# A grouped feed-forward stage: token lists held in SBUF, weights loaded by expert

### Which function is being tuned?

```python
# 6250 nodes, 100000 edges taken both ways, and self-loops; D=256, H=512, E=64 experts, top 2, CAP=1024
h = feats * rsqrt(deg_out)[:, None]
m = segment_sum(h[src], dst) * rsqrt(deg_in)[:, None]
x = m @ W_gc + b_gc + feats @ W_res + b_res
vals, idx = top_k(x @ Wg + bg, 2)
gates = softmax(vals)
# each token goes to its two experts, at most CAP tokens to one
h1 = gelu(einsum('ecd,edh->ech', h, w1) + b1[:, None, :])
h2 = einsum('ech,ehd->ecd', h1, w2) + b2[:, None, :]
core = sum over the token's two experts of gate * h2
y = x + core
y = batch_norm(y) * gamma + beta
return layer_norm(feats + y)
```

### Which lines change?

The lists have a layout that lets one load bring all of them into SBUF (1 MB, 64 rows of 16 bytes in each partition). VectorE copies the three words of a tile from there into one of eight slots (`kept`), five tiles ahead, in its own loop, after it has waited until the scatter that used the slot is done. SyncE no longer goes by tiles: it loads the weights of experts 0 and 1 before the lists, those of 2 to 7 right behind, and then those of expert e when expert e - 8 is done. The seven loads of x are put one behind each eight experts. The first layer's biases are loaded and turned before the last block is routed. Register values come from one packed table of tiles, and ScalarE reads its value ahead of the copy of the turned tile. Placing a block on VectorE has three small operations more.

```diff
+            def load_weights(e, s):
+                sp.dma_start(w1s[:, s, :, :], w1[ds(e, 1), :, :].rearrange("e (k p) h -> p (e k) h", p=P)).then_inc(w_in[s], 16)
+                sp.dma_start(w2s[:, s, :, :], w2[ds(e, 1), :, :].rearrange("e (k p) d -> p (e k) d", p=P)).then_inc(w_in[s], 16)
+                sp.dma_start(b2s[:, s, :], b2[ds(e, 1), :].to_broadcast([P, D])).then_inc(w_in[s], 16)
+            sp.wait_ge(summed, NB + 2)
             for s in range(2):
-                sp.wait_ge(x_out[s], x_out_total(s))
-            sp.wait_ge(tiles_ready, 1)
+                load_weights(s, s)
             for s in range(2):
                 sp.wait_ge(list_out[s], 16 * list_out_total(s))
+            sp.dma_start(lists_s[:, :, :].rearrange("p r c -> p (r c)"), lists.rearrange("(p r) c -> p (r c)", p=P)).then_inc(list_in, 16)
+            sp.wait_ge(tiles_ready, 1)
             last = sp.value_load(last_i[0:1, 0:1], min_val=1, max_val=TMAX)
-            with sp.Fori(0, TLOOP // RING) as i:
-                with sp.If(i * RING < last + 1):
-                    for s in range(RING):
-                        t = i * RING + s
-                        with sp.If(t < last + 1):
-                            code = sp.value_load(tile_i[0:1, 0, ds(t, 1)], min_val=0, max_val=(8 * NEXP * RING) - 1)
-                            e = sp.snap((code >> CE) & (NEXP - 1))
-                            j = sp.snap((code >> CJ) & (CAP // P - 1))
-                            ws = sp.snap(code & (RING - 1))
-                            sent, used, at = sp.to_reg(i * 16 + 16), sp.to_reg(t + 1), sp.snap(e * LROWS + j * P)
-                            sp.wait_ge(tiles_ready, 1)
-                            sp.wait_ge(y_out[s], sent)
-                            sp.wait_ge(tile_done, used)
-                            sp.dma_start(lt[:, s, :], lists[ds(at, P), :]).then_inc(list_in[s], 16)
-                            with sp.If(j == 0):
-                                sp.dma_start(w1s[:, ds(ws, 1), :, :].rearrange("p s k h -> p (s k) h"),
-                                             w1[ds(e, 1), :, :].rearrange("e (k p) h -> p (e k) h", p=P)).then_inc(w_in[s], 16)
-                                sp.dma_start(w2s[:, ds(ws, 1), :, :].rearrange("p s k d -> p (s k) d"),
-                                             w2[ds(e, 1), :, :].rearrange("e (k p) d -> p (e k) d", p=P)).then_inc(w_in[s], 16)
-                                sp.dma_start(b2s[:, ds(ws, 1), :].rearrange("p s d -> p (s d)"),
-                                             b2[ds(e, 1), :].to_broadcast([P, D])).then_inc(w_in[s], 16)
-                            with sp.Else():
-                                sp.sem_inc(w_in[s], 48)
-                for h, pieces in enumerate((range(0, NPC // 2), range(NPC // 2, NPC))):
-                    with sp.If(i == h + 1):
-                        for j in pieces:
-                            sp.dma_start(F[:, j * BLK7:(j + 1) * BLK7, :], blocks(xtab, j * BLK7, BLK7)).then_inc(x_in, 16)
+            for s in range(2, RING):
+                load_weights(s, s)
+            for s in range(RING - 2):
+                sp.wait_ge(w_in[s], 48)
+                sp.sem_inc(w_landed, 1)
+            with sp.Fori(1, NEXP // RING) as i:
+                for s in range(RING):
+                    e = i * RING + s
+                    freed = sp.value_load(ends_i[0:1, ds(e - RING, 1)], min_val=2, max_val=2 + TMAX)
+                    landed = sp.to_reg((i + (0 if s < 2 else 1)) * 48)
+                    sp.wait_ge(tiles_ready, 1)
+                    sp.wait_ge(y_ready, freed)
+                    load_weights(e, s)
+                    sp.wait_ge(tiles_ready, 1)
+                    sp.wait_ge(w_in[(s - 2) % RING], landed)
+                    sp.sem_inc(w_landed, 1)
+                sp.dma_start(F[:, ds((i - 1) * BLK7, BLK7), :], xtab[ds((i - 1) * (BLK7 * P), BLK7 * P), :].rearrange("(b p) d -> p b d", p=P)).then_inc(x_in, 16)
+            for s in range(RING - 2, RING):
+                sp.wait_ge(w_in[s], NEXP // RING * 48)
+                sp.sem_inc(w_landed, 1)
...
-            def fetch(t, i, s):
+            def fetch(t, s):
                 with pool.If(t < last + 1):
-                    listed, turned = pool.to_reg(i * 16 + 16), pool.to_reg(t + 1)
+                    turned = pool.to_reg(t + 1)
                     pool.wait_ge(tiles_ready, 1)
-                    pool.wait_ge(list_in[s % RING], listed)
+                    pool.wait_ge(lists_kept, turned)
                     pool.wait_ge(tx_done, turned)
-                    pool.indirect_dma_start(xg[:, s % RING, :], None, xtab, bass.IndirectOffsetOnAxis(ap=lt[:, s % RING, 0:1], axis=0)
...
-                            pool.indirect_dma_start(ytab, bass.IndirectOffsetOnAxis(ap=lt[:, s, 1:2], axis=0), yo[:, s, :], None,
+                            pool.indirect_dma_start(ytab, bass.IndirectOffsetOnAxis(ap=kept[:, s, 1:2], axis=0), yo[:, s, :], None,
...
+            act.wait_ge(built, NB * BPB + OHB)
+            act.dma_start(b1_s, b1).then_inc(b1_in, 16)
             turn_x(NPAIR - 1, 2)
             gate_exp(NPAIR - 1, (NPAIR - 1) % 2, 2)
+            act.wait_ge(b1_turned, 1)
+            nc.scalar.copy(b1T[:, :, :], bank[0][:, 0:HK * NEXP].rearrange("p (k e) -> p k e", k=HK)).then_inc(b1_ready, 1)
             turn_x(NPAIR, 1)
             gate_exp(NPAIR, NPAIR % 2, 1)
 
-            act.dma_start(b1_s, b1).then_inc(b1_in, 16)
-            act.wait_ge(b1_turned, 1)
-            nc.scalar.copy(b1T[:, :, :], bank[7][:, 0:HK * NEXP].rearrange("p (k e) -> p k e", k=HK)).then_inc(b1_ready, 1)
...
-            def gelu(t, s):
-                code = act.value_load(tile_i[0:1, 0, ds(t, 1)], min_val=0, max_val=(8 * NEXP * RING) - 1)
-                e = act.snap((code >> CE) & (NEXP - 1))
+            def expert_before(t):
+                return act.snap(act.value_load(tile_i[0:1, 0, ds(t, 1)], min_val=0, max_val=((XMAX + 1) << 2 * EB) - 1) & (NEXP - 1))
+            def gelu(t, s, e):
                 act.wait_ge(tile_done, t + (RING - 1))
                 act.wait_ge(b1_ready, 1)
                 act.wait_ge(h_done, t + 3)
@@ -826,11 +835,12 @@
                     for s in range(1, RING + 1):
                         t = i * RING + s
                         with act.If(t < last):
+                            e = expert_before(t)
                             turned(t + 1, s + 1)
-                            gelu(t - 1, s - 1)
+                            gelu(t - 1, s - 1, e)
                         with act.Else():
                             with act.If(t < last + 1):
-                                gelu(t - 1, s - 1)
+                                gelu(t - 1, s - 1, expert_before(t))
...
+            pe.wait_ge(b1_in, 16)
+            for k in range(HK):
+                m = pe.transpose(bank[0][:, k * NEXP:(k + 1) * NEXP], b1_s[:, k * P:(k + 1) * P], ident[0:NEXP, 0:NEXP])
+            m.then_inc(b1_turned, 1)
...
+            def slot_before(t):
+                return pe.snap(pe.value_load(tile_i[0:1, 0, ds(t, 1)], min_val=0, max_val=((XMAX + 1) << 2 * EB) - 1) & (RING - 1))
+            def layer1(t, s):
...
-            def tiles_from(i, s, slots):
+            def tiles_from(i, s):
                 t = i * RING + s
                 with pe.If(t < last):
-                    ws, ws_before = slots or parts_of(pe.snap(next_code, min_val=0, max_val=RING * RING - 1))
                     turn(t + 1, i + (s + 1) // RING, (s + 1) % RING)
-                    layer1(t, i + s // RING, s % RING)
+                    layer1(t, s % RING)
+                    layer2(t - 1, s - 1, slot_before(t))
                     if s < RING:
-                        following = slots_of(t + 1)
-                    else:
-                        pe.reg_mov(next_code, pe.value_load(tile_i[0:1, 1, ds(t + 1, 1)], min_val=0, max_val=RING * RING - 1))
-                    layer2(t - 1, s - 1, ws_before)
-                    if s < RING:
-                        tiles_from(i, s + 1, following)
+                        tiles_from(i, s + 1)
                 with pe.Else():
                     with pe.If(t < last + 1):
-                        ws, ws_before = slots or parts_of(pe.snap(next_code, min_val=0, max_val=RING * RING - 1))
-                        layer2(t - 1, s - 1, ws_before)
+                        layer2(t - 1, s - 1, slot_before(t))
...
-                dve.scalar_tensor_tensor(slot_f[:, 0:nb], expert[:, s, 0:nb], float(LROWS), rank[:, 0:nb], ALU.mult, ALU.add)
+                dve.tensor_copy(rank_i[:, 0:nb], rank[:, 0:nb])
+                dve.scalar_tensor_tensor(slot_f[:, 0:nb], expert[:, s, 0:nb], TPE * P / NSLOT, rank[:, 0:nb], ALU.mult, ALU.add)
+                dve.drain()
+                dve.tensor_scalar(deep[:, 0:nb], rank_i[:, 0:nb], P.bit_length() - 1, None, ALU.logical_shift_right)
                 dve.wait_ge(egap_ready, j + 1)
```

(113 more changed lines are left out.)

5 lines of the change are left out of this document (removed).

### What did one profiled run look like?

How to read it: one execution, slowest core, us unless ns; L and a number is a source line. 1 busy time by engine, 2 the same in 40 slices (tenths; PEclk the granted TensorE clock), 3 DMA queues, 4 the chain that set the end, 5 groups by cost and what they waited for, 6 DMA issues and landing times.

```text
span 1706.0 us, 43623 instructions
## 1 busy us (share of the span) xinstructions
PE 1490.9 (87%) x11580; PEld 1254.7 (74%) x11581; DVE 1090.5 (64%) x2369; ACT 692.7 (41%) x1579; POOL 507.8 (30%) x449
## 2 busy tenths in 40 slices
PE   5697675999999999999999993989999999999342
PEld 4576564888888888888888882877888888888242
DVE  7797989778878778787787863323333333333685
ACT  1356537443444444444444440333333333333247
POOL 1747610011211212112111122444555555454000
PEclk9898776999999999999999996999999999999665
DMA  8201327000000000000000002687767666765754
GB/s 260 93 24 43 99 100 259 14 26 13 13 25 12 25 12 13 25 12 25 12 13 25 12 16 85 209 253 221 226 210 221 207 202 192 227 199 164 287 170 151
DMA packets 163728, 187.47 MB, mean 110 GB/s; under 512 B 33877, under 2 KB 131960, under 8 KB 163523
## 3 DMA queue, kind: packets, MB, share of 16 engines
q1 hardware_dynamic: 143666, 149.93, 27.6%
q0 software_dynamic: 18144, 35.99, 6.9%
q10 hardware_dynamic: 1872, 1.02, 0.2%
HBM read 140.63 MB, written 51.34 MB: 113 GB/s over the span
## 4 chain that ended last, share of the span: by engine, by line
PE 73%; DVE 7%; ACT 4%; issue 4%; POOL 4%; DMA 3%; SPq 2%; DVEq 2%; ACTq 1%; POOLq 0%
PE banks L1012 33%; PE banks L1131 13%; PE banks L1122 12%; PE banks L1000 9%; DVE work L1227 2%; PE banks L1104 2%; POOL work L561 2%; POOL work L566 2%; PE banks L1031 1%; ACT big L858 1%; ACT work L648 1%; SPq L427 1%; DMA work<-ytab 1%; DMA work<-xtab,lt 1%; DVE big L1612 1%
## 5 line engine op out<-in xcount | busy, mean ns | idle before, releaser
L1012 PE MATMUL banks<-parts_r,counts_r 128*128 128x512 f32 x2401 | 604.0, 401 | 1.0 <-issue 1.0
L1012 PEld LDWEIGHTS banks<-parts_r,counts_r 128*128 128x128 f32 x2401 | 438.9, 189 | 87.1 <-issue 1.2
L752 ACT CAST counts_r<-banks 128x784 fp32r<-128x784 f32 x392 | 299.8, 816 | 429.1 <-PE banks L1000 411.4
L1227 DVE TENSOR_TENSOR work<-edge,iota_two 128x1024 bf16<-128x1024 bf16 (+1 forms) x784 | 433.3, 624 | 47.2 <-PE banks L1000 37.8
L595 POOL DMA_INDIRECT lists<-entry,slot x98 | 120.9, 1233 | 632.8 <-DVEq L1468 584.5
L1131 PE MATMUL banks<-big,work 128*128 x992 | 247.0, 393 | 3.4 <-ACT work L819 2.2
L1122 PE MATMUL banks<-work 128*128 128x128 f32 x1984 | 247.4, 279 | 1.5 <-issue 0.2
L1122 PEld LDWEIGHTS banks<-work 128*128 128x128 f32 x1984 | 235.1, 195 | 5.4 <-issue 5.4
L1131 PEld LDWEIGHTS banks<-big,work 128*128 128x128 f32 x992 | 180.2, 192 | 40.8 <-issue 16.0
L1000 PEld LDWEIGHTS banks<-work 128*128 128x128 bf16 x3136 | 153.0, 99 | 72.5 <-issue 67.6
L1000 PE MATMUL banks<-work 128*128 128x98 bf16 x3136 | 185.3, 211 | 17.7 <-DVE work L1227 9.1
(11 more groups left out here) (206 smaller groups left out, 1123.7 us busy)
## 6 DMA issues: line engine op xcount, KB each, us to landing
work<-in_L_gnn_w_dram SPq DMA_DIRECT2D x64, 512.0 KB, 4.1
big<-in_L_gnn_w_dram SPq DMA_DIRECT2D x64, 512.0 KB, 5.2
ytab<-zeros SPq DMA_DIRECT2D x1, 12416.0 KB
big<-in_L_gnn_b_dram SPq DMA_DIRECT2D x64, 128.0 KB, 5.7
restab<-big SPq DMA_DIRECT2D x7, 896.0 KB, 4.1
big<-xtab SPq DMA_DIRECT2D x7, 896.0 KB, 10.3
res_mem<-restab SPq DMA_DIRECT2D x24, 256.0 KB, 2.7
xtab<-pair_mem SPq DMA_DIRECT2D x24, 256.0 KB, 2.2
```

The source lines that it names most:

```text
L752: nc.scalar.copy(counts[h][:, :, i * WB * WN:(i + 1) * WB * WN].rearrange("p b (h w) -> p h b w", h=2), built_ps[i % 2][:, :, 0:WB * WV // ...
L1012: last = pe.matmul(agg_ps[h], counts[h][:, b, :], parts[:, b, :], start=(b == 0), stop=(b == NB - 1))
L1227: return dve.tensor_tensor(hot, digits.rearrange("p (c t) -> p c t", t=2).unsqueeze(2).to_broadcast([P, c, n, 2]), iota_two[:, 0:n, :].uns ...
```

### How long did it take before?

| | us |
|---|---|
| Median of 3 runs | 1710.14 (1709.48 to 1710.37) |
| The profiled execution, its own time | 1707.79 |
| Its span | 1706.0 |
| PE busy over the span | 1490.9 (87%) |
| DVE busy | 1090.5 (64%) |
| ACT busy | 692.7 (41%) |
| POOL busy | 507.8 (30%) |
| Layer 1 (L1122) and layer 2 (L1131) matmuls | 247.4 and 247.0 |
| Issues of expert weights, x64 each for w1 and w2 | 512.0 KB each |

### What was predicted before the run?

The prediction took TensorE, once fed, as the bound of the experts' stage, and summed 12 us (lists in SBUF) + 3 (start) - 1 (placements and table work) = 14 us gained: 1696 us, between 1689 and 1706 us.

### Faster or slower?

Change in run time: -1.5%.

The changed kernel takes 1685.4 us (median of 7 runs, 1681.58 to 1688.62), against 1710.57 us for the kernel before in the same sessions: a ratio of 0.985, with a 95% interval of 0.9835 to 0.9865. The profiled execution took 1684.63 us, with a span of 1682.8 us.

What follows compares the result with a forecast made beforehand.

Steps and rivals of the forecast that it cites:

- TensorE sets the pace, at 4.0 us a tile: Experts' stage: TensorE, once fed, is busy 99.23 of 100 us, so a faster list or weight load gains nothing there.
- The lists in SBUF gain 12 us in the first rounds: Experts' stage, 1100 to 1200 us: no gather waits behind the loads of x, now spread out; 12 us gained.
- The start gains 3 us: Start of the experts' stage: six gathers follow each other, though the first waits for the 1 MB load; 3 us gained.
- 1 us lost to longer placements: Path to the lists: two longer placements and the new table work cost 1 us.
- The way to a slower kernel, VectorE's new list copy using up the room before layer 1: VectorE: list copy and scatter wait at 1.3 us a tile lose 25 us, giving 1721 us; chance of slower 0.08.
- the room of 1.1 us: VectorE: its weight copy ends at 1206.30, 1.1 us before layer 1 begins at 1207.39.

### Why was the prediction wrong: right in its direction, too small in its gain?

**What made the kernel faster.** The main cause is a register read of ScalarE that no longer stands between TensorE's two layers. Moved alone, in the kernel before, it took the time from 1707.93 to 1689.68 us, 18 of the 25 us. In the changed kernel two things of about the same size add up, minus a loss at the start. A tile fell from 4.05 to 3.92 us, which on 124 tiles is 15.6 us; the time that TensorE lost in the first rounds of the stage fell from 15.3 to 2.0 us; and layer 1 began 5.75 us later. Together that is 23.1 us, and the spans differ by 23.2 us.

**"TensorE sets the pace, at 4.0 us a tile": the step that failed.** The prediction took a busy share of 99% for a floor, and let nothing but waits be gained. The shorter tile, 15.6 us, is the term that is missing from its sum. The tile was held by ScalarE. Between the copy of the turned tile and the gelu it read a register value, 0.67 us a tile, so that the gelu's output, which layer 2 loads as weights, came just too late to be loaded under the last matmuls of layer 1. The kernel before with nothing changed but the place of that read took 1689.68 us instead of 1707.93, with tiles of 3.85 us in place of 4.04. In 300 us TensorE was busy 296.5 us in both, with 1929 matmuls in one and 2025 in the other: busy time does not tell a full engine from one whose weight loads are not hidden. The rows that showed it stood in the page before: the gelu group with 82.9 us of idle time put down to "issue", and the weight loads of layer 2 with 40.8 us of idle time, which fell to 19.4.

**How much of it is the place of the read.** In the kernel before, all of the shorter tile. In the changed kernel, putting the read back cost only 5 us, with tiles of 3.95 us. The new packed value needs one register operation less, the idle time with the read put back is 0.59 us instead of 0.67, and in the tile read closely layer 2 starts 1.79 us behind layer 1 with the read late as with the read early. So the gains of the two steps don't add. That it is the shorter read, and not TensorE's register work or VectorE's new order, that brought the tile from 4.04 to 3.95 us was tested by no run.

**"The lists in SBUF gain 12 us in the first rounds": right, 13.3 us measured, and for the reason given as far as the runs go.** With the lists in SBUF, three and four loads of x in one cluster again cost nothing: the kernel took 1684.12 us, a ratio of 0.9855 beside the 0.985 of the changed kernel. Spreading the loads in the kernel before, without moving the lists, gave only 5.8 us. Since the order of the weight loads changed together with the lists, the lists were not tested alone, but TensorE's long waits of before were for gathers by a list. In the kernel before, a list of 2 KB asked for at 1118.98 us landed only at 1126.45, right behind the last of three loads of x at 1126.28, and its gather was issued at 1127.23. The Trainium skill's page "DMA: Bandwidth & Descriptors", section "Queues, rings and completion order", says that each DMA engine takes turns between the queues it has work for. The trace agrees: all that GpSimd, in another queue, had issued by 1115.98 us had moved by 1121.62, while two of the three loads that SyncE had issued by 1112.46 landed at 1123.65 and 1126.28. The gain also depends on the pace: with tiles of 3.85 us and the lists still in the queue, TensorE's two longest waits for a gather grew from 8.0 to 13.5 us.

**"The start gains 3 us": wrong in its sign, layer 1 began 5.75 us later.** The load of the lists took 4.8 us, where 4.4 were reckoned, and the six gathers followed each other; the first tile was turned 3.2 us later and the second 1.5 us earlier. But the report that the first weights had landed stood in SyncE's program behind 18 further issues, which took it until 1069.77 us. The prediction read the order of the loads and not that of the signal. With the report moved ahead of them, layer 1 started 6.9 us earlier and the kernel took 1678.13 us, a ratio of 0.9819 against 0.985. Without this error at the start the forecast would have been further off: it partly made up for the missing term of the tile.

**"1 us lost to longer placements": not shown.** The last work of placing on VectorE, a copy of the last routed entries, started at 1042.15 us of the span and not at 1041.11. But it started at 1043.82 and 1043.91 us in the two variants of the kernel before, whose placing is unchanged, and between 1041.46 and 1044.33 us in those of the changed kernel. Reckoned from that copy instead, layer 1 began 24.0 us later before, 28.7 us later in the changed kernel and 21.4 us later with the report moved ahead.

**The way to a slower kernel, VectorE's new list copy using up the room before layer 1, came about in part.** The wait for a scatter, which the prediction feared, is 4.0 us in all. With the list copied ahead of the result, about 1 us earlier in the tile, it is 71.9 us, and the kernel takes 1691.76 us. But VectorE's own instructions took most of the room of 1.1 us: from the end of the weight copy to layer 1 the median is now 0.34 us. Where VectorE's loop turns, it is idle for 2.06 us instead of 1.38 us before the weight copy, and this one tile in eight takes 4.42 us against 3.85 us for the others. On 124 tiles that is 8 to 9 us. It is also the whole difference between the changed kernel's tile (3.92 us) and that of the kernel before with the early read (3.85 us), whose trace has no such long tile at that place. This is read from the traces; no run took the loop turn away.

**What stays open.** How the 4.04 to 3.95 us of a tile with the read late divide between the packed table, TensorE's register work and VectorE's order; and what the kernel would gain if VectorE had more room at its loop turn.

### What carries over to other kernels?

Before an engine at 99% is taken for the limit, look at what its weight loads wait for: a producer that idles for "issue" between two of its instructions on every tile may be the real pace, and moving its register read ahead of a wait left none of that idle time here. Small loads that decide the next step do not belong behind bulk loads in one queue; keeping them on chip did more than spreading the bulk. When a queue is filled in one go, place the signals that consumers need ahead of the issues, since the issuing engine is held up as well. And when work moves to another engine, reckon its room at the turn of the loop, not in the usual tile.

### What did the runs show of the hardware?

- Reading one value into a register of ScalarE takes 0.28 us for the load alone, and 0.67 us of idle time with the register operations around it. With the read ahead of the wait, 1.3 us of idle time were left before all 496 activations.
- An issue on SyncE took 0.39 to 0.60 us for the first eight of the weights of experts 2 to 7, and up to 2.54 us after that: 18 issues took 19.5 us.
- The list of all tiles, 1 MB, was issued at 1048.73 us, landed 4.8 us later and was in use by VectorE at 1054.35 us, with the weights of the next experts behind it in the queue.
- The turn of a loop of eight tiles costs VectorE 0.68 us before its next copy: 2.06 us of idle time instead of 1.38 us.
